# Attention, routed feed-forward layer and two layer norms on 8 cores: expert products placed at other points, residual adds moved from TensorE to VectorE

## What was changed

- Stage 4 called `emit_me` after each pass from c = 1 on (seven products), stage 5 once, at step 2. Now stage 4 calls it after passes 3 and 7, and stage 5 at steps 2, 4, ... 16; a call does nothing once all eight experts are done.
- In stage 5 the residual `xtok` was added in PSUM by an identity matmul and ACT copied the sum to `iostg`. Now DVE adds PSUM and `xtok` into `iostg` in two halves. PE no longer waits for `xtok`.
- In the last stage the residual `axA` was added by an identity matmul for each half of a tile. Now DVE adds it in place in PSUM, in two halves, ahead of `bn_stats`.

```diff
-            if c >= 1:
+            if c in (3, 7):
                 emit_me_next()
...
         def p5_C_mm(lt):
             wait("tensor", "ve", ctxt_ve[lt])
-            wait("tensor", XSEM[lt % 4], xsd[lt])
...
             if lt - 1 in cw_sc:
-                wait("tensor", "sc", cw_sc[lt - 1])
+                wait("tensor", "ve", cw_sc[lt - 1])
...
-                mark = emi("tensor", lambda t, o=bank[:, 0:512], a=identb_s[:],
-                           b=xsl[:, oh * 512:oh * 512 + 512]:
...
+        def p5_CW(lt):
+            stg = iostg[:, (lt % 2) * 1024:(lt % 2) * 1024 + 1024]
+            xsl = xslot(lt)
+            wait("vector", "pe", wo_pe[lt])
+            wait("vector", XSEM[lt % 4], xsd[lt])
+            if lt - 2 in x2_sc:
+                wait("vector", "sc", x2_sc[lt - 2])
+            emi("vector", lambda v, o=stg[:, 0:512], a=pb[4][:, 0:512],
+                b=xsl[:, 0:512]: v.tensor_add(o, a, b))
+            cw_sc[lt] = emi("vector", lambda v, o=stg[:, 512:1024],
+                            a=pb[5][:, 0:512], b=xsl[:, 512:1024]:
+                            v.tensor_add(o, a, b), "ve")
             if lt + 4 < LT:
-                wait("gpsimd", "pe", wo_pe[lt])
+                wait("gpsimd", "ve", cw_sc[lt])
                 xsd[lt + 4] = emi("gpsimd", lambda g, lt2=lt + 4: g.dma_start(
                     xslot(lt2), xtok_t[lt2]), XSEM[lt % 4], 16)
...
-            if s == 2:
+            if s in (2, 4, 6, 8, 10, 12, 14, 16):
                 emit_me_next()
...
-                if lt > 0:
-                    emi("tensor", lambda t, o=bank[:, 0:512], a=identb_s[:],
-                        b=axA[:, lt * 1024 + oh * 512:lt * 1024 + oh * 512 + 512]:
-                        t.matmul(o, a, b, start=False, stop=False))
...
             wait("vector", "pe", ffn_pe[(lt, 1)])
+            emi("vector", lambda v, o=b0[:, 0:512], a=b0[:, 0:512],
+                b=axA[:, lt * 1024:lt * 1024 + 512]: v.tensor_add(o, a, b))
+            emi("vector", lambda v, o=b1[:, 0:512], a=b1[:, 0:512],
+                b=axA[:, lt * 1024 + 512:lt * 1024 + 1024]: v.tensor_add(o, a, b),
+                "ve")
+            wait("vector", "ve", cnt["ve"])
```

More of the change, by code:

```diff
@@ L702, in p5_C_mm @@
             wait("tensor", "ve", ctxt_ve[lt])
-            wait("tensor", XSEM[lt % 4], xsd[lt])
-            xsl = xslot(lt)
             mark = 0
             if lt - 1 in cw_sc:
-                wait("tensor", "sc", cw_sc[lt - 1])
+                wait("tensor", "ve", cw_sc[lt - 1])
             for oh in range(2):
@@ L716, in p5_C_mm @@
                         st=(kc == 0): t.matmul(o, a, b, start=st, stop=False))
-                emi("tensor", lambda t, o=bank[:, 0:512], a=onesrow_s[:],
-                    b=rows3b[0:1, 1024 + oh * 512:1024 + oh * 512 + 512]:
-                    t.matmul(o, a, b, start=False, stop=False))
-                mark = emi("tensor", lambda t, o=bank[:, 0:512], a=identb_s[:],
-                           b=xsl[:, oh * 512:oh * 512 + 512]:
+                mark = emi("tensor", lambda t, o=bank[:, 0:512], a=onesrow_s[:],
+                           b=rows3b[0:1, 1024 + oh * 512:1024 + oh * 512 + 512]:
                            t.matmul(o, a, b, start=False, stop=True), "pe")
             wo_pe[lt] = mark
+        def p5_CW(lt):
[10 more added lines that the diff above has]
+                            v.tensor_add(o, a, b), "ve")
             if lt + 4 < LT:
-                wait("gpsimd", "pe", wo_pe[lt])
+                wait("gpsimd", "ve", cw_sc[lt])
                 xsd[lt + 4] = emi("gpsimd", lambda g, lt2=lt + 4: g.dma_start(
                     xslot(lt2), xtok_t[lt2]), XSEM[lt % 4], 16)
[L729 to L737, removed]
         def p5_C_ln(lt):
@@ L743, in p5_C_ln @@
             stg = iostg[:, (lt % 2) * 1024:(lt % 2) * 1024 + 1024]
-            wait("vector", "sc", cw_sc[lt])
+            wait("vector", "ve", cw_sc[lt])
             emi("vector", lambda v, o=ls[:, 0:6], a=stg[:, 0:512]:
@@ L875, in build_program @@
                     st=(kc == 0): t.matmul(o, a, b, start=st, stop=False))
-            emi("tensor", lambda t, o=bank[:, 0:512], a=identb_s[:],
-                b=axA[:, oh * 512:oh * 512 + 512]:
-                t.matmul(o, a, b, start=False, stop=False))
         wait("tensor", "ve", ve_m)
```

## What the kernel has to compute

```python
q, k, v = heads(x @ Wq.T + bq), heads(x @ Wk.T + bk), heads(x @ Wv.T + bv)   # 16 heads of 64
logits = k @ W0 - 0.5 * sum(k * k)
alpha = softmax(logits over all positions and features)
N = alpha.T @ v ; D = sum(alpha, positions)
phi = softmax(q @ W0)
ctx = (phi @ N) / (phi @ D + 1e-6)
x = layernorm(x + ctx @ Wo.T + bo)                      # first residual
# feed-forward: one of E = 8 experts, chosen once for each sequence
base = x @ base_W.T + base_b
idx = argmin(losses(mean of x, mean of x * x))
h = relu(x @ down_W[idx] + down_b[idx])                 # rank 64
y = (h @ up_W[idx] + up_b[idx]) @ conv_W[idx].T + conv_b[idx]
x = layernorm(x + base + y)                             # second residual
```

## Baseline

| what | value |
|---|---|
| time, two runs | 670.25 and 717.38 us |
| the profiled execution: time, span | 672.63 us, 671.0 us (core 3) |
| spans of the 8 cores | 653.2 to 671.0 us |
| busy share PE, DVE, ACT | 71%, 32%, 36% |
| chain that ended last: PE, DMA, ACT | 53%, 25%, 11% |
| largest DMA piece of that chain: scr<-wuaug | 16% |

### Profiler output for the unedited kernel

One profiled execution on the slowest core, in us unless ns is written; L12 is line 12 of the kernel. 1 busy time (PEld: TensorE's weight loads), 2 busy tenths in 40 slices (PEclk: granted clock), 3 DMA queues, 4 the chain that ended last, 5 costly groups with the idle time before them and its releaser, 6 DMA issues.

```text
span 671.0 us, 8810 instructions; the slowest of 8 cores (653.2 to 671.0 us)
## 1 busy us (share of the span) xinstructions
PE 476.5 (71%) x2919; PEld 232.9 (35%) x2919; DVE 214.0 (32%) x581; ACT 241.9 (36%) x760; POOL 26.7 (4%) x54
## 2 busy tenths in 40 slices
PE   0789999987778665524523633389888848799995
PEld 0234444444444353212312312145444424333331
DVE  3000043446666531011011002035556557032332
ACT  0133300026665632102201206079888740234333
POOL 2010000000000000000000002000000000000000
PEclk9989999999999978568757766599999987999998
DMA  7579160051000074376457358723222900022222
GB/s 112 84 133 165 34 125 1 1 95 32 1 1 1 1 133 75 70 138 102 76 105 136 59 90 139 128 41 45 36 33 36 201 2 1 1 94 95 102 118 94
DMA packets 10429, 49.28 MB, mean 73 GB/s; under 512 B 1917, under 2 KB 3072, under 8 KB 7889
## 3 DMA queue, kind: packets, MB, share of 16 engines
q0 software_dynamic: 6864, 38.12, 33.3%
q1 hardware_dynamic: 3522, 10.60, 4.3%
HBM read 77.38 MB, written 9.45 MB: 129 GB/s over the span
## 4 chain that ended last, share of the span: by engine, by line
PE 53%; DMA 25%; ACT 11%; issue 4%; DVE 4%; POOL 1%; ACTq 0%; DVEq 0%; POOLq 0%
DMA scr<-wuaug 16%; PE pb L1036 8%; PE pb L320 7%; PE pb L716 6%; PE pb L459 6%; PE pb L279 6%; PE pb L354 4%; DMA axA<-xT 4%; DMA xstg<-xtok 4%; ACT scr L390 2%; ACT scr L395 2%; PE pb L1039 2%; DMA wg<-wk 1%; PE pb L1043 1%; PE pb L413 1%
## 5 line engine op out<-in xcount | busy, mean ns | idle before, releaser
L459 PE MATMUL pb<-wg,scr 128*65 128x512 bf16 x112 | 40.2, 518 | 89.1 <-DMA scr<-wuaug 81.9
L716 PE MATMUL pb<-wg,axD 128*128 128x512 bf16 x256 | 62.1, 386 | 28.9 <-DMA xstg<-xtok 16.7
L390 ACT ACTIVATE scr<-pb,mxb 128x64 bf16<-128x64 f32 x128 | 42.1, 329 | 94.8 <-DVE mxb L385 94.8
L279 PE MATMUL pb<-axA,wg 128*128 128x512 bf16 x224 | 57.8, 401 | 23.7 <-DMA axA<-xT 23.5
L463 ACT CAST scr<-pb 65x512 bf16<-65x512 f32 x16 | 9.3, 581 | 135.2 <-PE pb L456 133.0
L1036 PE MATMUL pb<-wg,axC 128*128 128x512 bf16 x240 | 56.7, 378 | 0.0
L354 PE MATMUL pb<-axA,wg 128*128 128x512 bf16 x224 | 53.6, 379 | 1.0 <-DVE axC L327 1.0
L320 PE MATMUL pb<-wg,axA 128*128 128x512 bf16 x224 | 53.6, 379 | 0.0
L459 PEld LDWEIGHTS pb<-wg,scr 128*65 128x65 bf16 x112 | 14.8, 143 | 110.4 <-issue 106.4
L667 ACT ACTIVATE axD<-pb,ddbuf 128x64 bf16<-128x64 f32 x128 | 46.7, 384 | 6.5 <-DVE ddbuf L656 6.5
L673 ACT ACTIVATE axD<-pb,ddbuf 128x64 bf16<-128x64 f32 x128 | 47.3, 391 | 0.0
(11 more groups left out here) (173 smaller groups left out, 724.8 us busy)
## 6 DMA issues: line engine op xcount, KB each, us to landing
wg<-wct POOLq DMA_DIRECT2D x8, 2048.0 KB, 15.7
out<-iostg SPq DMA_DIRECT2D x16, 512.0 KB, 2.6
axA<-xT POOLq DMA_DIRECT2D x4, 1024.0 KB, 13.5
wg<-wk POOLq DMA_DIRECT2D x2, 1024.0 KB, 10.5
wg<-wv POOLq DMA_DIRECT2D x1, 2048.0 KB, 27.5
wg<-wq POOLq DMA_DIRECT2D x1, 2048.0 KB, 14.2
wg<-wo POOLq DMA_DIRECT2D x1, 2048.0 KB, 15.6
xstg<-xtok POOLq DMA_DIRECT2D x8, 256.0 KB, 3.6
```

The lines of the kernel that those rows point to most:

```text
L279: st=(kc == 0): t.matmul(o, a, b, start=st, stop=False))
L390: sc.activation(o, i_, AF.Exp, bias=b, scale=1.0))
L459: st=(kc == 0): t.matmul(o, a, b, start=st, stop=False))
L716: st=(kc == 0): t.matmul(o, a, b, start=st, stop=False))
```

## On the chip

The kernel now needs 7.6% less time.

The changed kernel is faster: the ratio to the kernel before is 0.9242, with a 95% interval of 0.9195 to 0.929. The median over all executions is 630.33 us (618.7 to 647.08), against 682.64 us before (670.25 to 717.38); the profiled execution took 620.04 us, its span is 618.4 us (core 0, cores from 607.4 to 618.4 us). The medians hold executions in which one die ran at a lower clock; the ratio leaves those out.

A forecast was written before the change was run, and what follows sets the result against it. It took weight loads of the expert products to bound stage 4 and pace stage 5: stage 4 to 289 us, wait to 314, products to 419, stage 5 to 458, plus 116.5 and 1.5, 576 span, 578 us time, range 555 to 606.

The forecast's parts named there:

- stage 4 ends: Stage 4: eight passes of 5 us and two products of 6 us, 52 us, ending near 289 us, 115 us earlier.
- fourth load starts, in stage 5: Start of stage 5: after a 25 us wait for the tokens' tiles, reached at 314 us.
- eighth product done: Stage 5: five more products set the pace, 105 us in all, reaching 419 us.
- stage 5 ends: Stage 5: five full steps and the drain, about 39 us, end it near 458 us instead of 554.5.
- end of the span: Whole kernel: 458 + 116.5 + 1.5 = 576 us of span, 578 us of time.
- a pass of stage 4 was priced at 5 us: Stage 4: (167 - 82 - 46) / 8, about 5 us a pass; four passes, 20 us, cover a load.
- a period of load and product in stage 5 was priced at 21 us: Stage 5: load plus product, 15.5 + 5.5 = 21 us, outlasts two steps of 6.6 us and sets the pace.
- stage 5 would still wait about 25 us for the tokens' tiles behind a weight load: Start of stage 5: the tokens' tiles queue behind a weight load, so it still waits 25 us.
- five steps and the drain of the pipeline: End of stage 5, after the last product: about 39 us, with a step staying near 6.6 us.
- the last stage would gain nothing: Last stage: bank released after about 5.6 us, a tile about 5.1 us; nothing gained, 1.4 us more at the end.

## Afterwards

### Why the prediction was right in direction, with too large a gain

**The main cause.** A load of expert weights and the product that uses it must follow one another, because there is one buffer. Before, a load ran beneath one short pass, and PE waited 81.9 us for weights; now two loads run beneath four passes each and most of the others beneath two steps of stage 5, and PE waits 31.1 us. That the difference, 50.8 us, comes so close to the 52.6 us by which the span fell is in part chance, because PE's other waits changed as well: for example, 16.7 us for the tokens' tiles went, while 9 us for DVE's squares in stage 4 and 8.3 us for ACT in the last stage came. (With the places of the products changed alone, the wait for weights fell by 69.2 us and the span by 57.1 us.) What shows the cause is that the places of the products do it alone: with only the two call sites changed and both residual adds left on PE, the ratio was 0.923 (0.910 to 0.936), against 0.924 (0.920 to 0.929) for the whole change. The Trainium skill says, in Trainium Kernel Development and Optimization, Best Practices: "Double-buffer for performance: Overlap DMA with compute"; the two waits, 81.9 and 31.1 us, agree. It says this of double buffers; here one buffer was kept, and the overlap came from other work put between load and use.

**Forecast and outcome.** The forecast was 578 us with a range of 555 to 606 us; the profiled execution took 620 us, 42 us more. By its own marks:

| mark in the span | forecast | measured | added lag |
|---|---|---|---|
| stage 4 ends (the tokens' first tiles are issued) | 289 us | 306.0 us | 17.0 us |
| fourth load starts, in stage 5 | 314 us | 333.7 us | 2.7 us |
| eighth product done | 419 us | 455.5 us | 16.8 us |
| stage 5 ends (first matmul of the next stage) | 458 us | 499.5 us | 5.0 us |
| end of the span | 576 us | 618.4 us | 0.9 us |

**The first step that failed: a pass of stage 4 was priced at 5 us.** The price was had by subtraction: the stage's 167 us less PE's waits for weights and less the products, shared among eight passes. That left a pass as it ran right behind a product, for example in 4.5 us from 258.7 to 263.2 us, at a granted clock of 1.00. DVE's work between two passes (scaling N of the pass before, then squaring K for the next) had no price in it, for it ran while PE waited for weights (timeline of the kernel before: start us, us, engine, operation [idle before]):

```profile
264.31 1.43 DVE L533 TENSOR_TENSOR scr<-axD 128x512 bf16<-128x512 bf16 x4
...
275.42 3.17 PE L459 MATMUL pb<-wg,scr 128*65 128x512 bf16 x7 [12.34 <-DMA scr<-wuaug]
```

With the waits gone this work lies between the passes. Behind the first product a pass still took 4.4 us at a granted clock of 1.00; each of the three passes after it began with a wait of 1.80 us for DVE's squares and then took 6.3, 7.0 and 6.5 us at granted clocks of 0.73, 0.56 and 0.56. In all, four passes and a product took 34.1 us, the product 4.6 us of it, so 7.4 us a pass. With the squares put ahead of the scaling in DVE's list, the same work took 25.5 us, about 5.2 us a pass, near the forecast's price, and the kernel's ratio fell to 0.908 (0.900 to 0.916). Over the whole stage some 9 us of the difference are the wait for the squares, as two cores show whose granted clock stayed low; on the other six, whose clock rose with it (0.72 to 0.76 before, 0.89 to 0.94 then), some 4 us more are the clock. The Trainium skill's TensorE: Matmul & The Clock Gate, Architectural detail, calls the instruction queues of VectorE and ScalarE strictly first in, first out; this trace agrees, for in the last 1.7 us of an idle time of 3.56 us DVE had squares in its list that needed nothing more, behind a scaling that did.

**The second: a period of load and product in stage 5 was priced at 21 us.** The mechanism was right: with the later loads cut to half the period fell from 24.3 to 16.7 us and the time to 581 us. The size was off by the product: it was taken as 5.5 us, though the forecast itself had counted 6.5 us for the earlier products, for which PE had waited as well. In the mean it took 7.0 us, because PE came out of the wait for weights at the lower clock (seven matmuls of its first half in 3.17 us at a granted clock of 0.50, of its second half in 1.67 us at 1.00); where PE did not have to wait, a product took 4.6 us. The rest is the issue and a load of 15.7 to 17.0 us rather than 15.5. The Trainium skill's TensorE: Matmul & The Clock Gate, What's actually happening, gives 1.2 GHz after idling and 2.4 GHz when busy; 453 and 239 ns a matmul of 512 columns in these two rows agree with a factor near two.

**Smaller steps.** That stage 5 would still wait about 25 us for the tokens' tiles behind a weight load was right: 25.2 us. The fourth load was issued 2.4 us after the tokens' tile had landed, though the third product was done before that, at 328.5 us: POOL's list has the fifth tile's load ahead of it, which waits for DVE's add of the first tile. Behind the last product, five steps and the drain of the pipeline took 44.0 instead of 39 us; a step took 6.9 instead of 6.6 us, and the drain the rest. That the last stage would gain nothing was right: the bank was released after 5.56 us, forecast 5.6 us; a tile took 5.35 instead of 5.1 us, because from the released bank to the next tile's first add 5.15 us passed where 4.54 us had been counted, and the stage became 3 us longer, where with the add left on PE it took 90.1 us.

**The residual adds.** With the adds moved alone, and the products left in stage 4, the ratio was 0.985 (0.979 to 0.991). On top of the new places no gain is to be seen: stage 5 waits for loads, so a shorter list on PE became a longer wait for weights (31.1 us, against 12.7 us with the adds left on PE), and the last stage lost 3 us. The intervals leave open whether the adds, on top of the new places, gain or lose up to a per cent.

### What to carry to other kernels

To price a stage from which a wait is taken away, do not subtract the wait and keep the rest: list what the other engines do during the wait, in the order of their own lists, and put back what the freed engine will then wait for and the clock that it will then be granted. Where a load and its use alternate in one buffer, their sum is a period that other work can fill but not shorten; spread the uses so that the work between two of them is as long as the load. Work taken off an engine that waits for such a load only lengthens its wait.

### What was not expected of the hardware

A change of order in DVE's list alone, with the same matmuls on PE, went with a higher granted clock of TensorE in stage 4: on six of the eight cores it was 0.89 to 0.94 instead of 0.72 to 0.76, and on the slowest core the mean for the first matmul of a K feature tile (128 columns) fell from 272 to 236 ns. Gaps of 1.8 us between passes of 6 to 7 us were what had gone. On the other two cores the same gaps had gone and the clock stayed at 0.75 and 0.79, so the gaps are not the whole condition; what else decides is open.
